# Node stage: sums of group 1 ahead of the variance of group 0, and row work of the last two groups in turns

**Profiler page.** How to read it: one execution, slowest core, us unless ns; L and a number is a source line. 1 busy time by engine, 2 the same in 40 slices (tenths; PEclk the granted TensorE clock), 3 DMA queues, 4 the chain that set the end, 5 groups by cost and what they waited for, 6 DMA issues and landing times.

```text
span 2199.0 us, 54946 instructions
## 1 busy us (share of the span) xinstructions
PE 1844.0 (84%) x18497; PEld 1536.2 (70%) x18497; DVE 1611.0 (73%) x3832; ACT 1099.9 (50%) x2356; POOL 1331.7 (61%) x1357
## 2 busy tenths in 40 slices
PE   0297888888878788888679999999999999962897
PEld 0176766766666677777568998898989888952465
DVE  6687776767777688999626777777777777865664
ACT  4565555545555444444345566556665666530321
POOL 4677777777777777777525565565665655641411
PEclk9999999999999999999889999999999999985999
DMA  6445555555555567788600111101101111031300
GB/s 197 135 139 154 150 147 156 149 151 151 150 150 154 152 208 253 233 261 272 176 10 6 44 43 33 43 29 48 43 29 43 43 33 43 29 100 52 112 23 28
DMA packets 173989, 240.39 MB, mean 109 GB/s; under 512 B 39841, under 2 KB 135969, under 8 KB 173776
## 3 DMA queue, kind: packets, MB, share of 16 engines
q0 software_dynamic: 40816, 112.57, 17.5%
q1 hardware_dynamic: 115232, 107.40, 15.8%
q10 hardware_dynamic: 17856, 19.28, 2.6%
HBM read 189.02 MB, written 50.12 MB: 109 GB/s over the span
## 4 chain that ended last, share of the span: by engine, by line
PE 50%; POOL 11%; DMA 11%; issue 10%; DVE 10%; ACT 3%; SPq 1%; DVEq 1%; POOLq 0%; ACTq 0%
PE ps L1213 23%; POOL arena L672 10%; PE ps L1196 6%; PE ps L1225 5%; DMA arena<-gather_table,arena 4%; PE ps L1078 4%; PE ps L1329 3%; DMA arena<-in_wall 3%; PE ps L1342 3%; DMA xn_rows<-arena 2%; PE ps L1182 1%; PE ps L1058 1%; DVE arena L1479 1%; DVE acc L1487 1%; ACT big L757 1%
## 5 line engine op out<-in xcount | busy, mean ns | idle before, releaser
L672 POOL DMA_INDIRECT arena<-gather_table,arena x784 | 752.9, 960 | 247.0 <-issue 220.1
L1213 PE MATMUL ps<-arena,big 128*128 128x256 f16 (+1 forms) x4800 | 525.5, 270 | 0.0
L1078 PE MATMUL ps<-arena 128*128 128x128 f16 x6272 | 399.3, 224 | 134.7 <-DMA arena<-gather_table,arena 76.4
L1078 PEld LDWEIGHTS ps<-arena 128*128 128x128 f16 x6272 | 370.0, 100 | 179.5 <-issue 135.0
L1213 PEld LDWEIGHTS ps<-arena,big 128*128 128x128 f16 x4800 | 459.5, 98 | 50.9
L698 POOL TENSOR_TENSOR arena<-arena 128x512 f32<-128x512 f32 (+1 forms) x150 | 201.1, 1340 | 255.7 <-ACT arena L913 250.3
L806 ACT ACTIVATE arena<-ps 128x512 f16<-128x512 f32 x392 | 232.1, 592 | 223.3 <-PE ps L1058 223.0
L907 ACT ACTIVATE arena<-ps,b 128x256 f32<-128x256 f32 (+1 forms) x400 | 170.1, 490 | 341.9 <-PE ps L1196 167.3
L1479 DVE SCALAR_TENSOR_TENSOR arena<-ps,arena 128x512 f16<-128x512 f32 x392 | 258.2, 684 | 103.3 <-ACT arena L806 101.8
L791 ACT ACTIVATE ps<-arena 128x512 f32<-128x512 f32 x392 | 235.2, 600 | 117.4 <-DVE arena L1479 115.5
L1058 PE MATMUL ps<-arena 64*128 64x256 f32 x1568 | 227.9, 409 | 10.3 <-ACT ps L791 7.2
(11 more groups left out here) (213 smaller groups left out, 2521.2 us busy)
## 6 DMA issues: line engine op xcount, KB each, us to landing
arena<-in_ea SPq DMA_DIRECT2D x196, 128.0 KB
arena<-gather_table,arena POOLq DMA_INDIRECT x784
chosen_rows<-arena SPq DMA_DIRECT2D x48, 256.0 KB, 2.3
arena<-in_wall SPq DMA_DIRECT2D x16, 512.0 KB
split_weights<-arena SPq DMA_DIRECT2D x16, 512.0 KB
big<-in_x SPq DMA_DIRECT2D x7, 896.0 KB, 7.1
gather_table<-arena SPq DMA_DIRECT2D x7, 896.0 KB, 4.8
arena<-in_x SPq DMA_DIRECT2D x49, 128.0 KB, 2.8
```

Source lines behind the costliest of these rows:

```text
L672: g.indirect_dma_start(xg[:, e, :], None, table, bass.IndirectOffsetOnAxis(idx[:, e:e + 1].bitcast(mybir.dt.uint32), 0))\
L1078: i_ = mm(psS[:, c * W:(c + 1) * W], rows, oh[j % 2][:, e, :], start=e == 0 and part == 0, stop=e == GE - 1 and part == 1)
L1213: i_ = mm(pZ[b][:, k * NW:k * NW + cols(g)], w2[:, a_, c * H + j * P:c * H + (j + 1) * P], aT1[:, b_, c * NW:c * NW + cols(g)], start=c == ...
```

**Old kernel.**

| | before |
|---|---|
| median of 3 executions | 2200.98 us (2197.02 to 2201.39) |
| profiled execution, its own time | 2200.86 us |
| its span | 2199.0 us |
| PE busy | 1844.0 us (84%) |
| DVE busy | 1611.0 us (73%) |
| POOL busy | 1331.7 us (61%) |
| ACT busy | 1099.9 us (50%) |
| PE busy, 1098 to 1125 us (start of the node stage) | 15.01 of 27 us, granted clock 0.69 |
| PE busy, 1951 to 1970 us (its end) | 7.66 of 19 us, granted clock 0.72 |
| PE busy, 1970 to 1986 us (last row work) | 4.36 of 16 us, granted clock 0.61 |

**Computes.**

```python
# graph part, per node, after e = relu(ea @ ee_w1 + ee_b1) @ ee_w2 + ee_b2
agg = segment_sum(x[src] + e, dst)
h = (1.0 + eps) * x + agg
h = relu(_ln(h @ w1 + b1, g1, be1))          # 256 -> 1024
h = relu(_ln(h @ w2 + b2, g2, be2))          # 1024 -> 1024
y = h @ w3 + b3                              # 1024 -> 256
gnn = relu(_ln(x + y, bn_g, bn_b))
...
x = x + gnn(xn) + mix(xn)
x = x + ffn(_layernorm(x))                   # ffn: top_k over (x @ wr + br)
...
```

**Modification.** At the start, the sums of group 1 are prepared ahead of the variance of group 0 on TensorE and VectorE; their 16-bit halves go to words of the second layer's buffer, which are still free then. On ScalarE the high halves of group 1 are made next to those of group 0. At the end, the last two turns of GpSimd and VectorE are written out by hand for groups a = NN-2 and b = NN-1. Group b has row buffers of its own in `acc`; the loads for it wait for no store, the stores of group a are issued after the feed-forward weights are asked for, and `base_rows` of both groups stands last. In turn NN, TensorE runs layer 3 of group a in two parts with the variance of group b between them. The rest of the diff, left out here, gives functions these buffers and step numbers as arguments.

```diff
@@ -273,11 +277,23 @@
 
         def hs16(g):
 
-            if isinstance(g, int) and g == 0:
-                parts = zs_words[:, HC * NW:HC * NW + CC * NW].bitcast(f16).rearrange("p (k a b) -> p k a b", k=2, b=NW)
+            if isinstance(g, int) and g < 2:
+                parts = zs_words[:, HC * NW + g * CC * NW:HC * NW + (g + 1) * CC * NW].bitcast(f16).rearrange("p (k a b) -> p k a b", k=2, b=NW)
             else:
                 parts = accw[:, CC:2 * CC, ds((g - 1) * 2 * NW, 2 * NW)].rearrange("p k (a b) -> p k a b", b=NW)
             return [parts[:, k, :, 0:cols(g)] for k in range(2)]
+
+        def is_last(r):
+
+            return isinstance(r, int) and r == NN - 1
+
+        def own_rows(r):
+
+            return acc[:, CC:CC + 1, (NN - 2) * NW:(NN - 1) * NW] if is_last(r) else rows_u
+
+        def own_mix(r):
+
+            return acc[:, CC + 1:CC + 2, (NN - 2) * NW:(NN - 1) * NW] if is_last(r) else xmix
 
         a = Carver(aT_words)
         candidate = a(DIGITS + CANDS + 1)
...
@@ -451,7 +464,7 @@
                 body(g, stages(g))
             with eng.Fori(3, NN - 1) as g:
                 body(g, [True] * 5)
-            for g in range(NN - 1, NN + 3):
+            for g in range(NN - 1, NN + (1 if drained else 3)):
                 body(g, stages(g))
 
         block = ctx.enter_context(nc.Block())
...
+                if is_last(g):
+                    sp.wait_ge(s.xmix_in, 16 * g)
+                else:
+                    ge(sp, s.row_stored, 48 * g)
+                sp.dma_start(own_mix(g)[:, 0:n, :], xm_pairs[:, ds(2 * g, n), :]).then_inc(s.xmix_in, 16)
 
             def store_rows(g):
                 n = tiles_of(g)
                 sp.wait_ge(s.xn2_done, g + 1)
-                sp.dma_start(chosen_rows[:, ds(2 * g, n), 0, :], rows_u[:, 0:n, :]).then_inc(s.row_stored, 16)
+                sp.dma_start(chosen_rows[:, ds(2 * g, n), 0, :], own_rows(g)[:, 0:n, :]).then_inc(s.row_stored, 16)
                 sp.wait_ge(s.base_out, g + 1)
-                sp.dma_start(chosen_rows[:, ds(2 * g, n), 1, :], xmix[:, 0:n, :]).then_inc(s.row_stored, 16)
-                sp.dma_start(out_rows[:, ds(2 * g, n), :], xmix[:, 0:n, :]).then_inc(s.row_stored, 16)
+                sp.dma_start(chosen_rows[:, ds(2 * g, n), 1, :], own_mix(g)[:, 0:n, :]).then_inc(s.row_stored, 16)
+                sp.dma_start(out_rows[:, ds(2 * g, n), :], own_mix(g)[:, 0:n, :]).then_inc(s.row_stored, 16)
 
             residual_rows(0)
             mix_rows(0)
@@ -612,17 +628,17 @@
                 residual_rows(g)
             store_rows(NN - 3)
             mix_rows(NN - 2)
-            residual_rows(NN - 1)
             sp.wait_ge(s.z1_ready, ZB * NN)
             sp.dma_start(rows.rearrange("p a b -> p (a b)"), A.rows).then_inc(s.late_in, 16)
-            store_rows(NN - 2)
             mix_rows(NN - 1)
+            residual_rows(NN - 1)
             sp.wait_ge(s.y_ready, NN)
             for dst_, src_ in pick_loads:
                 sp.dma_start(dst_[:], src_).then_inc(s.late_in, 16)
             sp.wait_ge(s.ws_stored, 16 * WP)
             for dst_, src_ in ffn_loads:
                 sp.dma_start(dst_[:], src_).then_inc(s.ffn_in, 16)
+            store_rows(NN - 2)
             store_rows(NN - 1)
             sp.wait_ge(s.row_stored, 48 * NN)
             for j in range(4):
...
@@ -730,7 +758,19 @@
                 if do[1]:
                     total(s.z2_out, s.sum2, *((s.var1_ready, g_ + 1) if do[0] else (s.var2_ready, g_ - 1)), g_ - 1)
 
-            turns(pool, body)
+            turns(pool, body, drained=True)
+
+            a, b = NN - 2, NN - 1
+            powers(ve2, rs2, s.ve2_done, s.rstd2, b, tiles_of(b))
+            mixed(a)
+            powers(ve3, rs3, s.u_eps, s.u_rstd, a, tiles_of(a))
+            mixed(b)
+            biased(b)
+            batch_norm(a)
+            powers(ve3, rs3, s.u_eps, s.u_rstd, b, tiles_of(b))
+            powers(ve4, rs4, s.x2_eps, s.x2_rstd, a, tiles_of(a))
+            batch_norm(b)
+            powers(ve4, rs4, s.x2_eps, s.x2_rstd, b, tiles_of(b))
 
             pool.wait_ge(s.row_stored, 48 * NN)
             pool.wait_ge(s.pick_step, 20 + HOTS)
...
@@ -943,7 +983,7 @@
                         out1(b_)
                 if do[2]:
                     affine(zs2, g2c, be2c, s.norm2, s.relu2, g_ - 2)
-                if do[4]:
+                if do[4] and not (isinstance(g_, int) and g_ == 0):
                     high_sums(g_ + 1)
                 if do[1]:
                     for b_ in range(ZB - 1):
@@ -955,6 +995,7 @@
 
             act.wait_ge(s.edges_done, 1)
             high_sums(0)
+            high_sums(1)
             act.wait_ge(s.bias_step, 5)
             turns(act, body_n)
 
...
@@ -1215,17 +1256,18 @@
                                     start=c == 0 and a_ + b_ == 0, stop=c == HC - 1 and (a_, b_) == TERMS[-1])
                 i_.then_inc(s.z2_ready, 1)
 
-            def layer3(g):
+            def layer3(g, tiles):
 
                 ge(pe, s.u_done, g)
                 pe.wait_ge(s.a2_split, 4 * (g + 1))
-                for t in range(tiles_of(g)):
+                for t in tiles:
                     for k in range(HC):
                         for a_, b_ in TERMS:
                             i_ = mm(pY[:, t, :], aT2[:, a_, k * NW + t * P:k * NW + (t + 1) * P],
                                     w3[:, b_, k * C:(k + 1) * C],
                                     start=k == 0 and a_ + b_ == 0, stop=k == HC - 1 and (a_, b_) == TERMS[-1])
-                i_.then_inc(s.y_ready, 1)
+                if t == tiles_of(g) - 1:
+                    i_.then_inc(s.y_ready, 1)
 
             def variance(layer, step, ready, g):
 
...
@@ -1260,9 +1302,12 @@
                 mm(psCnt, found.broadcast_to((P, P)), own, start=True, stop=True).then_inc(s.cnt_ready, 1)
 
             def body_n(g, do):
+                first = isinstance(g, int) and g == 0
                 if do[0]:
                     for b in range(ZB):
                         layer1(g, b)
+                if first:
+                    node_sums(1)
                 if do[2]:
                     if do[1]:
                         pe.wait_ge(s.norm1, ZB * g)
@@ -1280,12 +1325,17 @@
                     spread(rs16[0], s.rs1_split, s.rsb1_ready, g)
                 if do[1]:
                     layer2(g - 1, 3, do[0])
-                if do[4]:
+                if do[4] and not first:
                     node_sums(g + 1)
-                if do[2]:
-                    layer3(g - 2)
-                if do[1]:
+                if isinstance(g, int) and g == NN:
+                    layer3(g - 2, (0,))
                     variance(1, s.sum2, s.var2_ready, g - 1)
+                    layer3(g - 2, (1,))
+                else:
+                    if do[2]:
+                        layer3(g - 2, range(tiles_of(g - 2)))
+                    if do[1]:
+                        variance(1, s.sum2, s.var2_ready, g - 1)
 
             pe.wait_ge(s.wq_split, 3)
             node_sums(0)
...
                 n = tiles_of(r)
                 shift(nm3, mv3, rs3, s.u_rstd, s.u_norm, 2 * r + 1, r)
                 for t in range(n):
-                    i_ = v.tensor_scalar(rows_u[:, t, :], rows_u[:, t, :], rs3[:, t:t + 1], nm3[:, t:t + 1],
+                    i_ = v.tensor_scalar(own_rows(r)[:, t, :], own_rows(r)[:, t, :], rs3[:, t:t + 1], nm3[:, t:t + 1],
                                          ALU.mult, ALU.add)
                 i_.then_inc(s.u_norm, 1)
 
-            def join(r):
...
             def body_n(g, do):
+                first = isinstance(g, int) and g == 0
+                if first:
+                    low_sums(1)
+                    node_sums(1)
                 if do[2]:
                     variance(ve2, 1, s.var2_ready, s.ve2_done, g - 2)
                 if do[3]:
-                    residual(g - 3)
+                    residual(g - 3, 8 * (g - 3))
                 if do[2]:
                     split_scale(rs2, rs16[1], s.rstd2, s.rs2_split, g - 2)
                 if do[3]:
...
@@ -1770,16 +1832,17 @@
                     scale(zs2, s.rsb2_ready, s.norm2, g - 2)
                     split(aT2, zs2, s.relu2, s.a2_split, g - 2, 0)
                 if do[3]:
-                    join(g - 3)
+                    join(g - 3, 8 * (g - 3) + 4)
                 if do[2]:
                     split(aT2, zs2, s.relu2, s.a2_split, g - 2, 1)
                 if do[0]:
                     variance(ve1, 0, s.var1_ready, s.ve1_done, g)
                 if do[3]:
                     finish_rows(g - 3)
+                    base_rows(g - 3)
                 if do[0]:
                     split_scale(rs1, rs16[0], s.rstd1, s.rs1_split, g)
-                if do[4]:
+                if do[4] and not first:
                     low_sums(g + 1)
                 if do[3]:
                     row_weights(g - 3)
@@ -1800,7 +1863,26 @@
             bias_means()
```

(90 more changed lines are left out.)

**Estimate beforehand.** It took the node stage as bound by TensorE in its middle, so early filling and row-work drain matter: 6.5 + 0.8 = 7.3 us of 2201 gives 2193.7 us; predicted 2194 us, range 2189 to 2199.

**After the run.** The edit hardly moved the run time (-0.32%).

The changed kernel took 2194.36 us in the median of 20 executions (2185.14 to 2200.32), the kernel before 2200.97 us (2195.66 to 2206.93, 20 executions): ratio 0.9968, 95% interval 0.9959 to 0.9978. By the ratio that is 7.0 us less (5 to 9 by the interval). The profiled execution has a span of 2191.1 us where the one before had 2199.0. Busy times hardly moved: TensorE 1840.4 us, VectorE 1613.6 us, GpSimd 1333.8 us, ScalarE 1100.8 us. The same work is done; it starts and ends in another place.

What follows compares the result with a forecast made beforehand.

Steps and rivals of the forecast that it cites:

- The fill: Start of the node stage: layer 2 of group 0 starts near 1125.5 instead of 1132.0, a gain of 6.5 us.
- layer 1 of group 1 starts right behind the first spread: Start of the node stage, TensorE: layer 1 of group 1 starts about 1117 instead of 1123.94, ending about 1125.
- the last split of group 0 plus two pairs of ScalarE activations: Limit of the first layer 2: split ends near 1123.8, two pairs of 0.84 us follow, layer 2 starts near 1125.5.
- The middle: TensorE bound turns of the node stage: they pass the 6.5 us gained at the start on.
- The end: Last layer 3 to the keys: layer 3 about 2.5 us sooner, product to keys longer, about 0.8 us remains.
- The last layer 3 was to come 2.5 us sooner: End of the node stage: VectorE splits group 24 ahead of group 23's join, bringing layer 3 forward by about 2.5 us.
- the way from its product to the keys: End of the node stage: from the last layer 3's product to the keys, 11.0 us instead of 9.4.
- The reason given for the longer way: Product to keys: VectorE waits with group 23's join undone, and both base sums stand ahead of the keys; 11.0 us.
- cutting layer 3 around the variance gains nothing: End of the node stage: splitting layer 3 around the variance gains nothing, since the squares arrive when layer 3 ends anyway.

**Why the prediction was right.**

**Main cause.** The sums of group 1 were taken out of the path between the first layer 1 and the first layer 2. From the end of the edge stage to the first layer 2 matmul it took 28.93 us after the change and 35.83 us before: 6.90 of the 7.90 us between the two profiled spans. With this part of the change alone the kernel took 0.9973 of the time before (0.996 to 0.9987), 5.9 us less, and in a first timing 0.9985 (0.9972 to 0.9998); the rest of the change alone gave 0.9994 (0.998 to 1.0009). From the end of the edge stage to the end of the span, two traces of the changed kernel are 9.0 and 8.8 us shorter than the kernel before, and two with this part alone 6.4 and 6.0. The whole change measured 0.9968 (0.9959 to 0.9978), 2194.36 us where 2194 was predicted; that the two lie so close is luck, as the interval reaches from 5 to 9 us.

**The fill, predicted at 6.5 us.** The prediction had two steps: layer 1 of group 1 starts right behind the first spread, and then the last split of group 0 plus two pairs of ScalarE activations, with which a product of group 1 leaves PSUM, limits layer 2. Both held. In the changed kernel layer 1 began 0.35 us behind the start of the spread, and the first layer 2 matmul waited 1.77 us for ScalarE, which itself had waited for the split; it came 1.71 us behind the end of the split, two pairs of 0.84 us. With four extra multiplications between the two splits (1.80 us) layer 2 came 17.14 us behind the first layer 1, where it came after 15.2 to 15.6 us without them. Layer 1 of group 1 had ended 1.76 us ahead of layer 2, so that much of the room stayed unused. Over all traces the fill is 35.83 and 34.77 us with late sums and 27.72 to 30.27 with early ones and no extra work (mean 29.14), so its worth is 6.2 us on average and 6.90 in the pair.

**The size of the fill depends on TensorE's clock.** Layer 1 of group 1 took 8.23 us at a granted clock of 0.65 in the kernel before and 6.80 us at 0.78 with the old start and the new end. In the old order it lies on the path; in the new one it is covered by ScalarE's wait. The very first layer 1 is on the path in both and took 5.41 us at a granted clock of 1.00, 6.84 at 0.78 and 8.31 at 0.64, in three kernels with early sums that are alike up to there. Counted from its end, the way to layer 2 took 22.25 and 20.77 us with late sums and 15.18 to 15.55 with early ones. 1.00 is the level of 2.4 GHz and 0.50 that of 1.2 GHz; in between, a stretch had a part at each. The Trainium skill says in "TensorE: Matmul & The Clock Gate", Part 1, that the idle array is held at half clock and that the number of slow matmuls varies from run to run of the same kernel. These traces agree: the last layer 3 ran at 0.50 behind 6.57 us of idle TensorE with the new end alone, and the same first layer 1 took 6.84 and 6.91 us in two traces of the changed kernel, and 5.41 us in one of a kernel that is the same up to there.

**The middle, predicted to pass the gain on.** 824.87 us before and 824.94 after. It held: no later wait paid anything back. With the early sums alone it was 825.06 us twice.

**The end, predicted at 0.8 us.** The last layer 3 was to come 2.5 us sooner, and the way from its product to the keys was to grow from 9.4 to 11.0 us; that leaves 0.9 us, and the 0.8 of the sum is a rounding. Measured from the variance matmul of the last group, layer 3 came 2.33 us sooner (9.70 instead of 12.03 us). From the last residual, which reads the product, to the keys it was 10.89 us instead of 9.34, so 1.55 longer (10.93 instead of 9.48 from the end of the product, as the prediction counts). A third term was not in the sum: the residual stood 4.22 us behind the start of layer 3 instead of 4.82, 0.60 sooner. In the old order it also waits for a store of the group before, which shares its buffer. It stood 4.82 to 4.91 us behind in three traces with the old end, though the layer took 4.05 to 4.68 us; with the new end nothing but the layer holds it, and it takes 4.2 to 5.3 us by the clock. The three terms give the 1.38 us by which the drain of the changed kernel is shorter. From the first layer 2 to the keys the new end is worth 0.9 to 1.4 us between kernels that are alike in all but the end.

**The reason given for the longer way held in part.** VectorE sat idle for 3.52 us ahead of the last residual with the join of the group before undone, as predicted. But what that join reads came from GpSimd only 0.67 us ahead of the residual, so most of the idle time was not there to be used. And of the two base sums that stand ahead of the keys, 0.68 and 0.42 us, the second already stood there in the kernel before, at 1982.00; only the first is new.

**A step that held only in part: cutting layer 3 around the variance gains nothing, since the squares arrive when layer 3 ends anyway.** In the kernel before the squares came 5.45 us after the start of the layer, which took 5.40, and in two traces of the changed kernel they came at the same point. There the cut seems to cost something: TensorE idles for 2.72 us ahead of the variance and then runs the second part of the layer where the spread could run, 8.36 us after the start of the layer; with the layer whole it would come at about 7.4 us, an estimate from the 5.50 us to the variance in the kernel before and the 1.88 us from there to the spread in a kernel with the layer whole. But in the other five traces the squares came 3.82 to 3.85 us after the start. In the three of these with the new end, the last layer 3 started 13.98 us after the start of the layer before it where that one was whole (one trace), and 13.60 us where it was cut (two traces): there the cut gained 0.4 us. So it gains a little or costs about 1 us by when the squares arrive, and the prediction took one arrival for all and did not ask what was put behind the second part. Its sum did not suffer.

**What stays open.** The stretch from the keys to the end, which the change hardly touches, was 215.93 us before and 215.18 to 215.26 in the two traces after, but 215.86 with the end alone. No experiment isolates that 0.7 us, which is a tenth of the gain. Nor is it shown what makes the squares of the last group early or late against TensorE.

**What to carry to other kernels.**

Where a pipeline fills, look for the first turn's preparation of the next group: in the steady state it hides behind other work, in the first turn it stands in the open on two engines at once, and here both were cleared. When an operation is cut so that a short one can go between its parts, check when the short one's input arrives and what then waits behind the second part. Compare traces that agree in that arrival: the trace with layer 3 whole, held against one of the changed kernel (13.98 and 15.20 us to the last layer 3), seems to show a cost of 1.2 us, but the squares were early in the one and late in the other. And where an unchanged stage varies by more than the change is worth, compare stretches between marks that the change doesn't move, and ask of a stretch with a changing clock whether it is on the path before you take it out: here a store hid it in the old order and nothing did in the new one.

**What the runs showed of the hardware.**

The edge stage is the same in all eight traces, and its end varied by 7.6 us, from 1095.17 to 1102.75 us. Its last window of matmuls waits for gathered rows (for 4.34 us in the changed kernel, on a gather); that this wait makes the spread is not shown. The two traces of the changed kernel differ by 4.2 us in the end of the edge stage and by 4.4 us in the span. The executions of the changed kernel spread from 2185 to 2200 us.

VectorE's halving of the sums (128x512, 32 to 16 bits) took 0.43 us ahead of the first layer 1, with GpSimd idle. The same instruction took 1.32 us in the changed kernel and 1.12 us with the start alone when GpSimd added squares beside it; the instruction behind it took 1.09 instead of 0.69. Beside GpSimd the two instructions of the early sums thus took about 1.3 us longer. They followed 7.18 us of idle VectorE and ended at 1115.54, ahead of the 1115.66 at which the variance matmul was done, so it cost nothing. The Trainium skill, "GPSIMD Engine Reference", section "Key points", says that the two engines share their SBUF interfaces and contend for them when VectorE reads two SBUF inputs or runs in a two-port mode; these rows agree for the second instruction, which reads two inputs; in which mode the first ran, no trace shows.
